# Edge sums of the later lots with the one-hots as weights and the rows as two parts

## The diff under test

For the lots 322 to 530 (segments 29 to 47, behind the counting) the operands change places: the one-hot is the weight, and the gathered row of 256 features moves past it. float32 operands are replaced by float32r ones: VectorE writes each gathered lot's rows as a rounded high part (a copy of 768 columns) and a low part (the rows minus the high part), and both are multiplied with the same one-hot. The sums of a lot come out with destinations on the partitions; ScalarE copies them to SBUF, and TensorE transposes them back into the bank from which VectorE adds. The plan counts 0.9 us instead of 1.3 us for such a lot; projections of the later tiles move one slot back. SBUF for the high parts comes in part from a descriptor scratch of 8192 bytes per partition instead of the default 16384.

```diff
+TURNED_FROM = 29
+HIGHS = 2
...
-        return base + (1 if t >= LATE_TILE else 3), base + (3 if t >= LATE_TILE else 7)
+        return base + (2 if t >= LATE_TILE else 3), base + (4 if t >= LATE_TILE else 7)
...
+        self.turned = (seg_start(TURNED_FROM), seg_start(D.segs - 1))
...
+        stored[-2] -= 2
...
-                pe += 1.3 + 0.28 * len(self.win.get(n - LEAD, ())) + (3.45 if n in self.project else 0.0)
+                pe += (0.9 if self.turned[0] <= n < self.turned[1] else 1.3) + 0.28 * len(self.win.get(n - LEAD, ())) + (3.45 if n in self.project else 0.0)
...
+            def take_sums(f):
+
+                until = lots_until(f)
+                width = (until - first_lot(f)) * DF
+                eng.wait_ge(s_pe, until)
+                if f >= F1 + 2:
+                    eng.wait_ge(s_turn, f - 1 - F1)
+                eng.activation(summed[:, f % 2, 0:width], ps_slot[:, SUM_BANKS[(f - F1) % 2], 0:width], ACT.Copy).then_inc(s_sum, 1)
...
+            def high_part(n):
+
+                k = n % RING0
+                eng.wait_ge(s_rows[k], 16 * LOT * (n // RING0 + 1))
+                if n >= N1 + HIGHS:
+                    eng.wait_ge(s_pe, n - HIGHS + 1)
+                eng.tensor_copy(rows[:, high_of(n):high_of(n) + LR].bitcast(f32r), rows[:, k * LR:(k + 1) * LR]).then_inc(s_high, 1)
+
+            def low_part(n):
+
+                k = n % RING0
+                eng.wait_ge(s_high, n - N1 + 1)
+                eng.tensor_tensor(rows[:, k * LR:(k + 1) * LR].bitcast(f32r), rows[:, k * LR:(k + 1) * LR],
+                                  rows[:, high_of(n):high_of(n) + LR], ALU.subtract).then_inc(s_low, 1)
...
+                if is_turned(n + 1):
+                    high_part(n + 1)
+                    low_part(n + 1)
...
+            def sum_turned(n):
+
+                f = fill_of(n)
+                eng.wait_ge(s_low, n - N1 + 1)
+                eng.wait_ge(s_oh, n + 1)
...
+                k = n % RING0
+                for c in range(LOT):
+                    for i, a in enumerate((high_of(n), k * LR)):
+                        last = eng.matmul(sum_part(n), onehot[:, n % HOTS, c, :].bitcast(f32r), rows[:, a + c * DF:a + (c + 1) * DF].bitcast(f32r),
+                                          start=(c == 0 and i == 0), stop=(c == LOT - 1 and i == 1))
+                last.then_inc(s_pe, 1)
+
+            def turn_sums(f):
+
+                eng.wait_ge(s_sum, f - F1 + 1)
+                eng.wait_ge(s_acc, first_lot(f))
+                for n in range(first_lot(f), lots_until(f)):
+                    for b in range(NB):
+                        a = (n - first_lot(f)) * DF + b * P
+                        last = eng.transpose(lot_part(n)[:, b * P:(b + 1) * P], summed[:, f % 2, a:a + P], ident[:, :])
+                last.then_inc(s_turn, 1)
...
-    nc = _bacc.Bacc("TRN2", target_bir_lowering=False, num_devices=1)
+    nc = _bacc.Bacc("TRN2", target_bir_lowering=False, num_devices=1, dynamic_dma_scratch_size=8192)
```

More of the change, by code:

```diff
@@ L669, in project_at @@
         if t == self.tiles - 2:
-            return base + 1, base + 2
-        return base + (1 if t >= LATE_TILE else 3), base + (3 if t >= LATE_TILE else 7)
+            return base + 2, base + 3
+        return base + (2 if t >= LATE_TILE else 3), base + (4 if t >= LATE_TILE else 7)
     def chain_at(self, t):
@@ L677, in chain_at @@
         elif t == self.tiles - 2:
-            base = seg_start(t + 1) + 3
+            base = seg_start(t + 1) + 4
         else:
-            base = seg_start(t + 1) + (5 if t >= LATE_TILE else 9)
+            base = seg_start(t + 1) + (6 if t >= LATE_TILE else 9)
         return base, base + 1, base + 2
@@ L686, in __init__ @@
         self.tail = self.nlot + SEAM
+        self.turned = (seg_start(TURNED_FROM), seg_start(D.segs - 1))
         last_window = D.nsub * 3 // 8
         self.counts_end = FIRST_WIN + last_window + LEAD + 4
+        assert self.counts_end <= self.turned[0]
         self.win = {}
@@ L856, in both_layers @@
         acc = sb("acc", [P, NQ, (WRAP + 1) * P], f32)
-        rows = sb("rows", [P, RING0 * LOT * DF], f32)
-        rows0 = rows[:, :].rearrange("p (k c d) -> p k c d", c=LOT, d=DF)
+        LR = LOT * DF
+        rows = sb("rows", [P, (RING0 + HIGHS) * LR], f32)
+        rows0 = rows[:, 0:RING0 * LR].rearrange("p (k c d) -> p k c d", c=LOT, d=DF)
+        summed = sb("summed", [P, 2, LOTS_PER_BANK * DF], f32)
         onehot = sb("onehot", [P, HOTS, LOT, W], f32)
@@ L939, in both_layers @@
         s_oh = sem("onehot")
+        s_high = sem("rows_high")
+        s_low = sem("rows_low")
+        s_sum = sem("sums_out")
+        s_turn = sem("sums_turned")
         s_deg = sem("degrees")
@@ L1013, in lots_until, with is_turned, lot_bank, first_lot @@
             return min(seg_start(s) + (i + 1) * LOTS_PER_BANK, seg_start(s + 1), PL.nlot)
+        N1, N2 = PL.turned
+        F1, F2 = fill_of(N1), fill_of(N2)
+        TURN_BANK = 1
+        SUM_BANKS = (COUNT_BANK, 0)
+        def is_turned(n):
+            return N1 <= n < N2
+        def lot_bank(f):
+            if f < F1:
+                return f % LOT_BANKS
+            if f < F2:
+                return TURN_BANK
+            return (f - F2) % LOT_BANKS
         def lot_part(n):
             a = (n - seg_start(seg_of(n))) % LOTS_PER_BANK * NQ * WIN
-            return ps_slot[:, fill_of(n) % LOT_BANKS, a:a + NQ * WIN]
+            return ps_slot[:, lot_bank(fill_of(n)), a:a + NQ * WIN]
+        def first_lot(f):
+            return lots_until(f - 1)
+        def sum_part(n):
+            f = fill_of(n)
+            return ps_slot[:, SUM_BANKS[(f - F1) % 2], (n - first_lot(f)) * DF:(n - first_lot(f) + 1) * DF]
+        def high_of(n):
+            return (RING0 + n % HIGHS) * LR
         weight_bank = (ps_proj, ps_aux)
@@ L1382, in build_onehot @@
                     eng.wait_ge(s_pe, n - HOTS + 1)
-                eng.activation(onehot[:, n % HOTS, :, :], gap[:, n % 2, :, :], ACT.Relu, scale=-1.0, bias=1.0).then_inc(s_oh, 1)
+                eng.activation(onehot[:, n % HOTS, :, :].bitcast(f32r), gap[:, n % 2, :, :], ACT.Relu, scale=-1.0, bias=1.0).then_inc(s_oh, 1)
+            def take_sums(f):
[5 more added lines that the diff above has]
+                eng.activation(summed[:, f % 2, 0:width], ps_slot[:, SUM_BANKS[(f - F1) % 2], 0:width], ACT.Copy).then_inc(s_sum, 1)
             def copy_weights(r):
@@ L1403, in _ @@
             for n in range(PL.slots):
+                if is_turned(n - 1) and n == lots_until(fill_of(n - 1)):
+                    take_sums(fill_of(n - 1))
                 if n + AHEAD < PL.nlot:
@@ L1417, in _ @@
                 if n < PL.nlot and s > 0:
-                    if j == 0 and s % WRAP == 0:
+                    late = 2 if s > TURNED_FROM else 0
+                    if j == late and s % WRAP == 0:
                         wrap(s)
-                    if j == 2 and s % WRAP == 0:
+                    if j == late + 2 and s % WRAP == 0:
                         eng.wait_ge(s_ring, ring_before(s))
@@ L1448, in accumulate @@
                 s, j = seg_of(n), n % LOTS
-                eng.wait_ge(s_pe, lots_until(fill_of(n)))
+                if is_turned(n):
+                    eng.wait_ge(s_turn, fill_of(n) - F1 + 1)
+                else:
+                    eng.wait_ge(s_pe, lots_until(fill_of(n)))
                 if n > 0:
@@ L1621, in _ @@
             for n in range(PL.slots):
[L1622 to L1629, removed]
+                for ended in (n - 2, n - 1):
+                    if is_turned(ended) != (ended == n - 2):
+                        continue
+                    if 0 <= ended < PL.nlot and ended + 1 == lots_until(fill_of(ended)):
+                        for lot in range(lots_added, ended + 1):
+                            s, j = divmod(lot, LOTS)
+                            if j == 0:
+                                off = starts(s)
+                            accumulate(lot, off)
+                        lots_added = ended + 1
                 for u, half in PL.pieces.get(n - 1, ()):
                     add_dense(u, half)
+                if is_turned(n + 1):
+                    high_part(n + 1)
+                    low_part(n + 1)
                 if n in STAGE_A:
@@ L1664, in sum_lot @@
                 f = fill_of(n)
-                if f >= LOT_BANKS:
+                if f in (F2, F2 + 1):
+                    eng.wait_ge(s_sum, F2 - F1)
+                    if f == F2 + 1:
+                        eng.wait_ge(s_acc, N2)
+                elif f >= LOT_BANKS:
                     eng.wait_ge(s_acc, lots_until(f - LOT_BANKS))
@@ L1671, in sum_lot @@
                 last.then_inc(s_pe, 1)
+            def sum_turned(n):
+                f = fill_of(n)
+                eng.wait_ge(s_low, n - N1 + 1)
+                eng.wait_ge(s_oh, n + 1)
+                if f == F1:
+                    eng.wait_ge(s_ev, D.nsub)
+                elif f == F1 + 1:
```

(11 more changed lines are left out.)

## What the kernel has to compute

```python
h = jnp.maximum(_layernorm(x, axis=-1), 0.0)
# first layer, 8 edge types
h_all = jnp.einsum('ni,roi->rno', h, weight)
messages = segment_sum(h_all[edge_types, src], dst, num_segments=6250)
x = x + messages + bias
h = jnp.maximum(_layernorm(x, axis=-1), 0.0)
# second layer
out = segment_sum(norm[:, None] * (h @ W)[src], dst, num_segments=6250) + b
x = x + leaky_relu(out, 0.2)
```

## The kernel as it stood

| | |
|---|---|
| time, median of 3 | 2244.95 us (2242.99 to 2245.31) |
| the profiled execution | 2245.87 us, its span 2241.7 us |
| busy: PE, PEld, DVE, ACT, POOL | 87%, 79%, 56%, 71%, 72% |
| gathers (L1131) | 1612, mean 951 ns; the last starts at 2140.1 us |
| edge sums (L1669) | 6448 matmul passes, 869.5 us |
| dense pieces (L1731) | 325.8 us into one set of banks, 298.0 us into another |

### Its profile

How to read it: one execution, slowest core, us unless ns; L and a number is a source line. 1 busy time by engine, 2 the same in 40 slices (tenths; PEclk the granted TensorE clock), 3 DMA queues, 4 the chain that set the end, 5 groups by cost and what they waited for, 6 DMA issues and landing times.

```text
span 2241.7 us, 43956 instructions
## 1 busy us (share of the span) xinstructions
PE 1949.1 (87%) x14027; PEld 1773.2 (79%) x14027; DVE 1251.4 (56%) x3564; ACT 1584.6 (71%) x3885; POOL 1620.3 (72%) x1719
## 2 busy tenths in 40 slices
PE   1467787788789898878979999999999999999898
PEld 1456777777688787767878889899999999999887
DVE  7457657657566865856666643232332333545458
ACT  6646767778687878777777877777686777776640
POOL 2777777777777777777777677777777777777716
PEclk9788998989899999989989999999999999999999
DMA  9535556545666475565566575765556565665658
GB/s 297 159 109 148 154 151 183 162 143 166 180 193 197 141 212 152 157 187 164 167 209 186 166 229 169 215 184 148 167 163 170 149 173 151 165 158 140 162 105 113
DMA packets 366984, 377.93 MB, mean 169 GB/s; under 512 B 238627, under 2 KB 288036, under 8 KB 366628
## 3 DMA queue, kind: packets, MB, share of 16 engines
q0 software_dynamic: 85312, 221.42, 35.4%
q1 hardware_dynamic: 236772, 110.05, 18.3%
q10 hardware_dynamic: 44672, 43.64, 5.9%
HBM read 299.78 MB, written 75.19 MB: 167 GB/s over the span
## 4 chain that ended last, share of the span: by engine, by line
PE 52%; POOL 20%; issue 9%; ACT 8%; DVE 4%; DMA 2%; ACTq 1%; DVEq 0%; POOLq 0%
POOL rows_f L1131 19%; PE ps_slot L1669 18%; PE ps_slot L1731 12%; PE ps_proj L1685 11%; PE ps_aux L1731 9%; PE ps_slot L1699 2%; DMA rows_f<-table,idxT 2%; ACT gap_f L1375 2%; ACT staged_f L1310 2%; ACT wide_f L1368 1%; ACT onehot_f L1383 1%; DVE acc_f L1599 1%; POOL recs_f L1119 1%; ACT acc_f L1296 1%; DVE hots_f L1559 1%
## 5 line engine op out<-in xcount | busy, mean ns | idle before, releaser
L1131 POOL DMA_INDIRECT rows_f<-table,idxT x1612 | 1533.4, 951 | 502.4 <-issue 475.2
L1669 PE MATMUL ps_slot<-onehot_f,rows_f 128*128 128x128 f32 x6448 | 869.5, 287 | 153.2 <-DMA rows_f<-table,idxT 127.3
L1669 PEld LDWEIGHTS ps_slot<-onehot_f,rows_f 128*128 128x128 f32 x6448 | 824.7, 200 | 184.3 <-DMA rows_f<-table,idxT 139.5
L1375 ACT ACTIVATE gap_f<-iota,keyT 128x128 bf16<-128x128 bf16 x1614 | 527.4, 394 | 69.4 <-ACT staged_f L1310 46.9
L1310 ACT ACTIVATE staged_f<-ps_slot 128x392 uint8<-128x392 f32 x784 | 333.5, 493 | 172.8 <-PE ps_slot L1699 172.7
L1556 DVE TENSOR_TENSOR hots_f<-ps_slot,keys_f 128x392 bf16<-128x392 bf16 x784 | 276.5, 353 | 293.4 <-PE ps_slot L1699 292.2
L1685 PE MATMUL ps_proj<-w0t,acc_f 128*128 128x256 f32 x1568 | 360.5, 384 | 1.4 <-DVE acc_f L1461 1.4
L1383 ACT ACTIVATE onehot_f<-gap_f 128x384 f32<-128x384 bf16 x538 | 277.2, 515 | 115.9 <-PE ps_slot L1669 115.5
L1461 DVE TENSOR_TENSOR acc_f<-ps_slot,acc_f 128x256 f32 x538 | 226.8, 422 | 189.8 <-PE ps_slot L1669 121.8
L1731 PE MATMUL ps_slot<-wide_f,stash_f 128*128 128x512 f32 (+1 forms) x1346 | 325.8, 385 | 1.3 <-issue 1.2
L1685 PEld LDWEIGHTS ps_proj<-w0t,acc_f 128*128 128x128 f32 x1568 | 295.4, 193 | 38.7 <-DVE acc_f L1461 1.6
(11 more groups left out here) (164 smaller groups left out, 863.4 us busy)
## 6 DMA issues: line engine op xcount, KB each, us to landing
rows_f<-table,idxT POOLq DMA_INDIRECT x1612
abuf_f<-counts_d SPq DMA_DIRECT2D x57, 320.0 KB
stash_f<-table SPq DMA_DIRECT2D x14, 1280.0 KB, 7.7
table<-hs_f SPq DMA_DIRECT2D x48, 256.0 KB
xt_f<-in_x_dram SPq DMA_DIRECT2D x48, 128.0 KB
out_dram<-xt_f SPq DMA_DIRECT2D x48, 128.0 KB
xres<-in_x_dram SPq DMA_DIRECT2D x9, 640.0 KB, 13.5
table<-xres SPq DMA_DIRECT2D x9, 640.0 KB, 5.6
```

What stands on the lines that cost most here:

```text
L1131: eng.indirect_dma_start(rows0[:, k, c, :], None, V["table0"], bass.IndirectOffsetOnAxis(ap=idxT[:, n * LOT + c:n * LOT + c + 1], axis=0)) ...
L1375: last = eng.activation(gap[:, n % 2, c, :], iota[:, :], ACT.Abs, scale=-1.0, bias=V["key"][:, n * LOT + c:n * LOT + c + 1])
L1669: last = eng.matmul(o[:, b * W:(b + 1) * W], rows0[:, k, c, b * P:(b + 1) * P], onehot[:, n % HOTS, c, :], start=(c == 0), stop=(c == chun ...
```

## Measured

Slower: a run takes 2.9% more time than it did.

The changed kernel takes 2310.45 us (median of 8 runs, 2307.92 to 2313.75), the kernel before 2245.13 us beside it: 1.0293 times as long, 95% interval 1.0282 to 1.0304. The profiled execution has a span of 2308.9 us, 67.2 us more than before.

The account below looks back on a forecast made before the run. The prediction took GpSimd's row of gathers plus a nearly fixed tail as the bound. To the kernel before it added 40 us for gathers held by the copy, with near-zero gain from TensorE, giving 2284 us, range 2243 to 2318.

Parts of the forecast that it names:

- GpSimd's gathers set the pace, and time freed on TensorE brings nothing: Lots 322 to 530: gathers run at GpSimd's own pace, so freed TensorE time starts none earlier; gain 2 us at most.
- A lot's sums take 0.95 to 1.1 us of TensorE instead of 1.5, which frees about 85 us: Lots 322 to 530: six passes of 256 columns and two transposes replace 12 passes of 128, freeing about 85 us over 209 lots.
- The copy takes 0.57 us, the subtraction 0.95 us, and VectorE has room: Per lot, VectorE gains a 768-column float32 copy, about 0.57 us, and a subtraction, about 0.95 us; it was a third busy.
- The copy holds gathers, by 0.19 us a lot (40 us), at most 0.26 us (54 us): Over 209 lots, the one-input SBUF-to-SBUF copy stretches gathers running beside it: 40 us taken, up to 54 us, all on the path.
- The mis-sized term: Copy of 0.57 us covers one of two holding moments in a 1.25 us cycle: 0.57 x 0.57 / 1.25, about 0.26 us.
- The subtraction costs nothing but VectorE's time: Per lot, the subtraction adds about 0.95 us to VectorE; no gather delay was counted for it.
- Nothing is lost elsewhere, 2 us gained at most: Outside the copy's hold on gathers, no loss was counted; dense products running earlier gain near zero, 2 us at most.

## Review

### Why the prediction was right, and in which step it was wrong

The main cause: the two VectorE operations that make the high and low parts hold GpSimd's gathers, which set the pace of the whole stretch. The gathers were busy for 1585.5 us instead of 1533.4 us, and with both operations cut to 8 of 768 columns and everything else kept the kernel took 2258.05 us instead of 2310.45 us. That is 52 of the 65 us by which the change made it slower.

- *GpSimd's gathers set the pace, and time freed on TensorE brings nothing.* Right. TensorE's busy time in a window of 200 us fell from 200 to 186.5 us, and the gathers there started later, not earlier. With the operations cut to 8 columns, when nothing held the gathers, no gather of the changed lots started earlier than before either, and the kernel was 0.6% slower.
- *A lot's sums take 0.95 to 1.1 us of TensorE instead of 1.5, which frees about 85 us.* Too much, though nothing hung on it. From 1600 to 1800 us, at a granted clock of 1.00, the six passes took 0.94 us a lot and the two transposes 0.31 us, 1.25 us together, which frees an estimated 0.25 x 209 = 52 us.
- *The copy takes 0.57 us, the subtraction 0.95 us, and VectorE has room.* Right in size: 572 and 958 ns. A reduction of 942 ns a lot, added alone to the kernel before, left the gathers as they were and cost 0.2%.
- *The copy holds gathers, by 0.19 us a lot (40 us), at most 0.26 us (54 us).* The mechanism is right, the size wrong. In the changed kernel 22.8 us stand behind copies, 0.11 us a lot. Added alone to the kernel before, in a place where it waited for a gather's data, the copy cost 18 us. The rows behind the prediction showed gathers held at their end alone (both had begun before VectorE's operation); that there is a second moment came out right. The mis-sized term is what each moment costs, 0.57 x 0.57 / 1.25 for both together. At its start a gather loses only what is left of the copy beyond 0.13 us, as it ends 0.82 us behind the copy and takes 0.95 us anyway. At its end it is held only by a copy that began earlier, while 36 copies that began 0.55 to 0.75 us into a gather, with the copy added alone, didn't hold it and got longer themselves.
- *The subtraction costs nothing but VectorE's time.* This step failed: the holding was put down to one-input operations alone, and the subtraction's part was set at nothing without a reason. In the changed kernel 29.0 us stand behind subtractions, more than behind copies. A two-input operation of 949 ns a lot, added alone to the kernel before, cost 63.5 us (ratio 1.0276), and with the copy replaced by a two-input operation the changed kernel took 2348.62 us.
- *Nothing is lost elsewhere, 2 us gained at most.* Wrong by some 13 us, which stayed with the operations cut to 8 columns. In the profile of that run GpSimd sits idle between gathers for 8.2 us more than before, waiting for row buffers that TensorE frees later, and about 2.5 us more lie behind the last gather. Whether the plan or the longer way from the gather over VectorE to TensorE makes the waits isn't shown. The full change has 10.2 us more behind the last gather, where TensorE has 6.5 us more to do (95.5 against 89.0 us); moving tile 47's projection one slot earlier left the time at 2310.63 us, so what makes these is open.

The time, 2310.45 us, fell into the range (2243 to 2318 us), 26 us above the likeliest value of 2284 us. That it did is in part luck, as errors of opposite sign helped: the copy was priced at 40 us and cost about 23 us, the subtraction at nothing and cost about 29 us, all else at nothing and cost about 13 us.

The Trainium skill, "SBUF — State Buffer", section "Who interferes with whom", says that VectorE and GpSimd share a second pair of SBUF ports: a VectorE copy or one-input operation that uses both ports excludes GpSimd, one with two SBUF inputs excludes a GpSimd instruction that reads SBUF, and a reduction excludes neither. The traces agree: the copy held gathers at two moments, the operation with two SBUF inputs at one, the reduction of 942 ns at none. The same section infers that a two-input operation doesn't disturb the making of descriptors; here the indirect gathers, whose row numbers lie in SBUF, were held by it for 63.5 us, and the measurement decides. That the start of a gather is where it reads those numbers, and the end where it writes, fits this, but no run looked inside a gather.

### What to carry to other kernels

Where indirect gathers set the pace, look at each new VectorE operation first by its operands and then by its length: with 768 float32 columns a lot added alone, two SBUF inputs cost 2.8%, a copy 0.8% and a reduction 0.2%. Before relieving an engine that is 100% busy, look whether another engine's row has gaps longer than its own issue time; here GpSimd's had none, so TensorE's relief was worth nothing. An added operation that nobody waits for, in the kernel before, prices such a loss by itself.

### What the runs showed of the hardware that was not expected

- An operation of VectorE with two SBUF inputs holds the start of a gather: with one of 0.95 us added alone to each of the lots, 138 gathers ended about 0.82 us behind it, up to 1.72 us long instead of 0.95 us. It didn't hold a gather's end. One with one input in PSUM and one in SBUF held nothing, though it wrote up to 512 columns to SBUF (81 gathers of the kernel before started under such an operation and took at most 0.95 us).
- A copy holds both moments; where it holds the end, the gather ends 0.12 us behind it. The time between them is free: with the copy added alone, 42 copies (0.55 to 0.59 us long) that began in the first 0.25 us of a gather lengthened none of these gathers.
- The holding goes the other way too. A copy that began at 1703.91 us, 0.60 us into a gather, left the gather at 0.95 us and took 0.73 us itself instead of 0.55 us; in all, 36 copies that began 0.55 to 0.75 us into a gather took 0.58 to 0.73 us, and none of their gathers over 0.96 us.
- TensorE's granted clock was 1.00 from 1800 to 2000 us before, where TensorE was busy throughout. After the change it was 0.90 in the mean there, with TensorE busy for 173.5 of 200 us: from 1880 to 1890 us it was 0.50, which is the lower level of 1.2 GHz, and in the 10 us before, where the clock had begun to fall, TensorE had been busy for 5.5 us.
